# A selective scan with one scan instruction over three channel blocks of a state, and another order of work in a step

### What does this kernel compute?

```python
def step(h, inp):                       # one pixel; h is [batch, 192 channels, 16 states]
    d_t, x_t, b_t, c_t = inp
    h = jnp.exp(d_t[..., None] * A) * h + (d_t * x_t)[..., None] * b_t[:, None, :]
    y_t = jnp.einsum('bdn,bn->bd', h, c_t)
    return (h, y_t)
...
proj = seq @ W_proj.T + b_proj          # -> x_in (192), delta (192), B (16), C (16)
delta = softplus(delta + dt_bias)
y = selective_scan(x_in, delta, A, Bm, Cm, D)      # includes + x_in * D
out = y @ W_out.T + b_out
```

### What does the change do?

Four tiles get one column ahead of each channel block (393 columns instead of 392). In that column the decay is 0, the row of B is 1 and delta*u holds the state of the step before (`first_column`, on ScalarE, before each drive of VectorE). One scan over 3 x 393 columns then replaces the three of states 0, 1, 2, 4, 5, 8, 9, 10, 12, 13 and 14; state 6 and the pooled ones keep three. The decays of a pooled state may be written only after the whole scan ahead of them where that is one instruction. The order of work changes as well: projections follow the state's addition and spread on TensorE and have other positions, y is finished at position 4 instead of 3, the residuals stand at 11, 15 and 15 instead of 11, 13 and 15, the statistics at 3 of the next step instead of the end of this one, softplus at 6 instead of 4, the normalisation at 13 of the step before.

```diff
+TE = TS + 1
...
-        ISSUE = (1, 2, 3, 5, 6, 7, 9, 11, 13, 15)
+        ISSUE = (0, 1, 4, 5, 7, 8, 9, 10, 13, 14)
+
+        RESIDUAL = (11, 15, 15)
...
+        def fused(n):
+
+            return not pooled(n) and n != 6
...
@@ sync
-                        if q == 3:
+                        if q == 4:
                             store_bc(i, j + 1)
...
-                    if j == 0:
+                    if j == 1:
                         store_stat(i)
@@ tensor
                     for n in range(NST):
+                        add_state(i, *divmod(j * NST + n - BACKLOG, NST))
+                        if not pooled(n):
+                            spread(i, *divmod(j * NST + n + 1 + pooled(n + 1), NST))
                         if n in ISSUE:
                             group = ISSUE.index(n)
                             for ci in range(ND):
...
-                        add_state(i, *divmod(j * NST + n - BACKLOG, NST))
-                        if not pooled(n):
-                            spread(i, *divmod(j * NST + n + 1 + pooled(n + 1), NST))
@@ scalar
+            def first_column(i, j, n):
+
+                act.wait_ge(dub_done, at(i, j, NV, nth(n) + 1))
+                if j % STEPS == 0:
+                    a_(du[:, j % 2, :, 0], zero[:], ACT.Copy).then_inc(first_set, 1)
+                else:
+                    act.wait_ge(state_kept, i * (STEPS * NST - 1) + ((j - 1) * NST + n + 1))
+                    a_(du[:, j % 2, :, 0], state[:, n, :], ACT.Copy).then_inc(first_set, 1)
...
-                act.wait_ge(h_done, at(i, j, NST * ND, (n - 1) * ND + k + 1 + 4 * ND))
+                act.wait_ge(h_done, at(i, j, NST * ND, (n + 4) * ND if fused(n - 1) else (n + 3) * ND + k + 1))
                 a_(Db[:, k, 0:TS], delta[:, j % 2, k, :], ACT.Exp, scale=aneg[:, k, n:n + 1]).then_inc(decayp_done, 1)
...
                     for n in range(NST):
+                        if pooled(n):
+                            decay_psum(i, j, n, 1)
                         if n > 0 or j > 0:
                             keep_state(i, *divmod(j * NST + n - 1, NST))
+                        if pooled(n):
+                            decay_psum(i, j, n, 2)
+                        if n - 1 in ISSUE[:PREP]:
+                            keep(i, j + 1, ISSUE.index(n - 1))
                         if not pooled(n + 3):
-                            decays(i, *divmod(j * NST + n + 3, NST))
-                        if n == 0:
-                            normalise(i, j + 1)
-                        if n == 4:
+                            decays(i, *divmod(j * NST + n + 3, NST), 0)
+                        if not pooled(n + 3):
+                            decays(i, *divmod(j * NST + n + 3, NST), 1)
+                        if not pooled(n + 1):
+                            first_column(i, *divmod(j * NST + n + 1, NST))
+                        if not pooled(n + 3):
+                            decays(i, *divmod(j * NST + n + 3, NST), 2)
+                        if n == 6:
                             softplus(i, j + 1)
-                        if n == 8:
+                        if n == 9:
                             middle_part(i, j + 1)
+                        if n == 13:
+                            normalise(i, j + 2)
                         if pooled(n + 1):
                             decay_psum(i, j, n + 1, 0)
-                        if n + 1 in ISSUE[:PREP]:
-                            keep(i, j + 1, ISSUE.index(n + 1))
-                        if pooled(n + 1):
-                            decay_psum(i, j, n + 1, 1)
-                            decay_psum(i, j, n + 1, 2)
@@ gpsimd
-                        if n == 5:
+                        if n == 7:
                             rest_b(i, j + 1)
-                        if n == 6:
+                        if n == 8:
                             add_softplus(i, j + 1)
-                        if n == 9:
+                        if n == 10:
                             low(i, j + 1)
-                        if n == 10:
+                        if n == 11:
                             times_u(i, j + 1)
@@ vector
+                dve.wait_ge(first_set, at(i, j, NV, nth(n) + 1))
...
-                v.tensor_tensor(Db[:, :, 0:TS], du[:, j % 2], Bb[:, 0:TS].unsqueeze(1).to_broadcast([128, ND, TS]), ALU.mult).then_inc(dub_done, 1)
+                v.tensor_tensor(row.rearrange("p (k x) -> p k x", k=ND) if fused(n) else Db[:, :, 0:TE], du[:, j % 2], Bb[:, 0:TE].unsqueeze(1).to_broadcast([128, ND, TE]), ALU.mult).then_inc(dub_done, 1)
...
+                    if fused(n):
+                        v.tensor_tensor_scan(h[:, n % 4].rearrange("p k x -> p (k x)"), decay[:, nth(n) % 4].rearrange("p k x -> p (k x)"), row,
+                                             0.0, ALU.mult, ALU.add).then_inc(h_done, ND)
                     else:
-                        v.tensor_tensor_scan(h[:, n % 4, k, :], decay[:, nth(n) % 4, k, :], Db[:, k, 0:TS], start, ALU.mult, ALU.add).then_inc(h_done, 1)
+                        for k in range(ND):
+                            start = 0.0 if j == 0 else state[:, n, k:k + 1]
+                            v.tensor_tensor_scan(h[:, n % 4, k, 1:TE], decay[:, nth(n) % 4, k, 1:TE], Db[:, k, 1:TE], start, ALU.mult, ALU.add).then_inc(h_done, 1)
...
                     for n in range(NST):
                         if not pooled(n):
                             drive(i, j, n)
-                        if n == BACKLOG - 1:
+                        if n == 3:
+                            statistics(i, j - 2)
+                            if j == 1:
+                                image_statistics(i)
+                        if n == BACKLOG:
                             finish_y(i, j - 1)
-                        if n in ISSUE[PREP:]:
-                            residual(i, j - 1, ISSUE.index(n) - PREP)
+                        for k in range(ND):
+                            if n == RESIDUAL[k]:
+                                residual(i, j - 1, k)
                         scan(i, j, n)
-                    statistics(i, j - 1)
-                    if j == 0:
-                        image_statistics(i)
+            statistics(PAIRS, -2)
```

More of the change, by code:

```diff
@@ L1238, in scan_block @@
         delta = sb("delta", [128, 2, ND, TS])
-        du = sb("du", [128, 2, ND, TS])
+        du = sb("du", [128, 2, ND, TE])
         bval = sb("b", [PARTS3, TS])
         rest = sb("rest", [PARTS3, TS])
-        bcs = sb("bcs", [PARTS3, 2, TS], BF16)
+        bcs = sb("bcs", [PARTS3, 2, TE], BF16)
         crep = sb("crep", [128, CRING, CN, TS])
@@ L1245, in scan_block @@
         dubp = sb("dub_pool", [128, ND, TS])
-        decay = sb("decay", [128, 4, ND, TS])
-        h = sb("h", [128, 4, ND, TS])
+        decay = sb("decay", [128, 4, ND, TE])
+        h = sb("h", [128, 4, ND, TE])
+        zero = sb("zero", [128, ND])
         state = sb("state", [128, NST, ND])
@@ L1254, in scan_block @@
         stat = sb("stat", [128, ND, 3])
-        Db = ctx.enter_context(nc.psum_tensor("l2_psum_dub", [128, ND, 512], F32))
+        dub = ctx.enter_context(nc.psum_tensor("l2_psum_dub", [128, ND * 512], F32))
+        row = dub[:, 0:ND * TE]
+        Db = dub[:].rearrange("p (k x) -> p k x", k=ND)
         Yb = [bank(f"psum_y{k}") for k in range(ND)]
@@ L1268, in scan_block @@
         decay_done, decayp_done, dub_done, dubp_done = sem("decay"), sem("decay_psum"), sem("du_b"), sem("du_b_pool")
+        first_set = sem("first_column")
         h_done, hc_done = sem("scanned"), sem("h_c")
@@ L1271, in scan_block @@
         ys_done, out_done, stored = sem("y_plus_du"), sem("out"), sem("stored")
-        st_done, stat_done, stat_stored = sem("stats6"), sem("stat"), sem("stat_stored")
+        stat_done, stat_stored = sem("stats"), sem("stat_stored")
         block = ctx.enter_context(nc.Block())
@@ L1348, in store_stat @@
             def store_stat(i):
-                sp.wait_ge(stat_done, i + 1)
+                sp.wait_ge(stat_done, i * (STEPS + 1) + 3)
                 met()
@@ L1462, in spread @@
                 pe.wait_ge(dub_done, at(i, j, NV, nth(n) + 1))
-                mm(Bb[:, 0:TS], sel[:, n, :], bcs[:, j % 2, :], start=True, stop=True).then_inc(b_done, 1)
+                mm(Bb[:, 0:TE], sel[:, n, :], bcs[:, j % 2, :], start=True, stop=True).then_inc(b_done, 1)
             def add_state(i, j, n):
@@ L1473, in _ @@
             pe.wait_ge(consts, 16 * 9)
-            pe.wait_ge(ready, 7)
+            pe.wait_ge(ready, 12)
             for k in range(ND):
@@ L1522, in keep @@
                         act.wait_ge(split, at(i, j, 3))
-                    a_(bcs[:, j % 2, :], Pb[0:PARTS3, 0:TS], ACT.Identity, bias=b_bc[:, 0:1])
+                    a_(bcs[:, j % 2, 1:TE], Pb[0:PARTS3, 0:TS], ACT.Identity, bias=b_bc[:, 0:1])
                     a_(bval[:], Pb[0:PARTS3, 0:TS], ACT.Identity, bias=b_bc[:, 0:1]).then_inc(p_kept, 1)
@@ L1538, in middle_part, with decays @@
```

(75 more changed lines are left out.)

1 line of the change is left out of this document (removed).

### Where does the old version spend its time?

One profiled execution on the slowest core, in us unless ns is written; L12 is line 12 of the kernel. 1 busy time (PEld: TensorE's weight loads), 2 busy tenths in 40 slices (PEclk: granted clock), 3 DMA queues, 4 the chain that ended last, 5 costly groups with the idle time before them and its releaser, 6 DMA issues. The chain is left out here.

```text
span 9992.6 us, 127174 instructions
## 1 busy us (share of the span) xinstructions
PE 8306.1 (83%) x37557; PEld 5054.1 (51%) x37557; DVE 7459.1 (75%) x8825; ACT 4684.6 (47%) x9720; POOL 5005.5 (50%) x1965
## 2 busy tenths in 40 slices
PE   7999999996666664888888888888888888889999
PEld 4666666665554552444444444444444444456666
DVE  3555555555999997999999999998999999933333
ACT  1222222224555553555555555555555555534444
POOL 0000000003766664788788787887878878800000
PEclk9999999998888886999999999999989999989999
DMA  5656666563232322222222222222222222234444
GB/s 138 156 143 151 151 146 156 142 151 71 63 82 68 77 77 72 69 72 77 70 70 77 69 73 74 72 76 68 73 76 71 71 75 71 71 108 124 125 119 116
DMA packets 333310, 952.60 MB, mean 95 GB/s; under 512 B 69200, under 2 KB 201200, under 8 KB 310896
## 3 DMA queue, kind: packets, MB, share of 16 engines
q1 hardware_dynamic: 310576, 789.77, 30.9%
q0 software_dynamic: 11264, 77.21, 3.3%
q10 hardware_dynamic: 10752, 77.10, 2.3%
HBM read 778.67 MB, written 165.21 MB: 94 GB/s over the span
## 5 line engine op out<-in xcount | busy, mean ns | idle before, releaser
L1643 POOL TENSOR_TENSOR l_hc<-l_h,l_crep 128x1176 f32<-128x1176 f32 x1024 | 2737.7, 2681 | 896.9 <-DVE l_h L1682 443.3
L433 PE MATMUL l_psum_conv<-l_hi,l_toep 112*128 112x432 f16 (+8 forms) x9600 | 2587.3, 332 | 10.5 <-issue 8.2
L1470 PE MATMUL l_psum_y<-l_hc,l_ident 128*128 128x392 f32 x6168 | 2232.5, 504 | 121.6 <-DVE l_y L1688 119.3
L1682 DVE TENSOR_TENSOR_SCAN l_h<-l_decay,l_state,l_psum_dub 128x392 f32<-128x392 f32 x2016 | 1930.1, 1013 | 22.0
L1470 PEld LDWEIGHTS l_psum_y<-l_hc,l_ident 128*128 128x128 f32 x6168 | 1207.9, 198 | 1040.8 <-issue 274.5
L433 PE MATMUL l_psum_conv<-l_lo,l_toep 112*128 112x416 f16 (+5 forms) x4800 | 1591.6, 332 | 0.0
L912 POOL TENSOR_TENSOR l_acc<-l_acc,l_prod 96x1568 f32<-96x1568 f32 x224 | 1014.3, 4530 | 535.7 <-ACT l_prod L1028 520.2
L1555 ACT ACTIVATE l_decay<-l_delta,l_aneg 128x392 f32<-128x392 f32 x2313 | 1261.4, 610 | 3.2 <-POOL l_delta L1599 2.5
L433 PEld LDWEIGHTS l_psum_conv<-l_hi,l_toep 112*128 112x128 f16 x9600 | 947.6, 99 | 612.8 <-issue 17.4
L1665 DVE TENSOR_TENSOR l_psum_dub<-l_du,l_psum_b 128x1176 f32<-128x1176 f32 x768 | 1064.5, 1386 | 75.8 <-POOL l_du L1604 36.8
L389 POOL DMA_DIRECT2D l_x<-in_x x32 | 16.5, 516 | 1984.4 <-DVEq L648 1929.8
(11 more groups left out here) (227 smaller groups left out, 12468.1 us busy)
## 6 DMA issues: line engine op xcount, KB each, us to landing
l_toep<-taps_l SPq DMA_DIRECT2D x384, 645.8 KB
l_crep<-bc_seq SPq DMA_DIRECT2D x1028, 196.0 KB, 3.4
l_toep<-taps_l SPq DMA_DIRECT2D x384, 173.2 KB
l_brep<-bc_seq SPq DMA_DIRECT2D x514, 98.0 KB, 3.2
l_x<-x SPq DMA_DIRECT2D x132, 294.0 KB, 4.7
x<-l_xo SPq DMA_DIRECT2D x130, 294.0 KB, 3.5
l_x<-in_x POOLq DMA_DIRECT2D x32, 1176.0 KB, 8.4
x<-l_out ACTq DMA_DIRECT2D x32, 1176.0 KB, 8.7
```

The costliest lines, as they stand in the source:

```text
L433: last = mm(CV[j][:, i0 * B:(i0 + n) * B], rows_[:, r * PITCH:r * PITCH + OUT], img[:, p, i0 + d:i0 + d + n, c * B:(c + 1) * B], start=(d ...
L1470: last = mm(Yb[k][:, 0:TS], ident[:], hc[:, n % RING, k, :], start=(n == 0), stop=(n == NST - 1))
L1643: nc.gpsimd.tensor_tensor(hc[:, n % RING], h[:, n % 4], crep[:, q % CRING, n % CN, :].unsqueeze(1).to_broadcast([128, ND, TS]), ALU.mult). ...
L1682: v.tensor_tensor_scan(h[:, n % 4, k, :], decay[:, nth(n) % 4, k, :], Db[:, k, 0:TS], start, ALU.mult, ALU.add).then_inc(h_done, 1)
```

### How long did it take before?

| what | value |
|---|---|
| median of 3 runs | 9999.24 us (9981.26 to 10003.23) |
| the profiled execution | 9994.31 us, span 9992.6 us |
| busy over the span | PE 83%, DVE 75%, ACT 47%, POOL 50% |
| busy in 3700 to 8700 us (scan stage) | PE 3979.97, DVE 4541.82, ACT 2706.88, POOL 3951.11 of 5000 us; granted clock 0.91 |
| DVE drive, L1665, 128x1176 | 1386 ns each, x768 |
| DVE scan with a constant start, L1682, in 5000 to 6000 us | 953 ns each, x72 |
| DVE statistics: L1699 (three a step), L1700 | 548 and 1361 ns each |
| ACT decay, L1555 and L1560, one channel block | 610 and 589 ns each |
| ACT keep of a projection for delta, L1517 and L1518 | 0.59 and 0.58 us |

### What was expected?

VectorE was taken to bound the kernel: 8.1 us gained against about 10.3 us of cost, net +2.2 us a step, times 64 about +140 us, near 10,130 us. Otherwise than its rival, it expected 9,920 to 10,320 us.

### Did it help?

Run time went up by 5.0%.

The changed kernel takes 10,496.64 us (median of 4 runs, 10,492.3 to 10,502.86) against 9,997.35 us (4 runs) before on the same chip: ratio 1.0503, 95% interval 1.0484 to 1.0521, 499 us slower. The profiled execution took 10,496.62 us with a span of 10,494.9 us. Nearly all of it lies in the 64 steps of the scan stage: over eight steps, from one instruction of VectorE to its eighth recurrence, a step now takes 81.92 us on average and took 74.24 us before. That is 7.68 us more, and times 64 it is 492 us.

A forecast was written before the change was run, and what follows sets the result against it.

The forecast's parts named there:

- the wait for the last sum before y goes: Before y: finishing it one state later, its last addition first in TensorE's queue, takes away VectorE's 3.3 us wait a step.
- the residual waits of before, counted as gone: At the residuals: VectorE's earlier wait for the output projection, 1.8 us a step, is counted within the 8.1 us gain.
- residual 0: At residual 0, position 11: VectorE keeps a wait of about 1.1 us a step.
- net: Per step of 16 states: gain 8.1 us, cost about 10.3 us, net +2.2 us; slower by over 0.2% had chance 0.63.
- VectorE bounds the stage, and scans, y and residuals set a step's length: Scan stage: VectorE sets the time, busy about 68 us of a 73.8 us step and idle for 6.
- Softplus at position 6 makes VectorE wait: Before state 7's scan: ScalarE needs 8.7 us or more, VectorE arrives after 4.3; wait 4.4 us, up to 6.
- Residuals 1 and 2 back to back leave a bare wait for the projection: At position 15: projection 2 may start only after residual 1, and its six passes leave a wait of 3.1 us.
- The late y costs 1.5 us: After y: TensorE, long idle, must add state 0 and spread state 5 within one shorter scan; first column delayed; 1.5 us.
- The sum of single costs: Per step: softplus wait, residual waits and late y, sized singly, add to a cost of about 10.3 us.
- The fused scan saves 0.27 us a state: In 11 states a step: one scan of 1,179 columns saves two fixed costs and three state operands, 3.0 us in all.
- The rival of the prediction: TensorE keeps full clock, fused scan saves 0.4 us: 1 to 2 us gained a step; faster by over 0.2% had 0.31.

### Why it was slower as forecast, but over three times as much

**The main cause.** The change slows the kernel by its order of work, not by its fused scan: with three scans for each state again and everything else as changed, the kernel took 10,507 us (1.0519 of the kernel before), against 10,497 us (1.0503) with the fused scans. With softplus moved from position 6 to 8, residual 1 from 15 to 14, and y finished at 3 instead of 4, the changed kernel took 9,603 us, 0.9617 of the kernel before. Each of the three alone gave back 4.3, 2.1 and 4.3% of the kernel before's time. The extra column of each channel block and its copy by ScalarE stand in all these kernels, also in the fast one; the wait for the first column was 0.7 us a step in the changed kernel. VectorE's idle time in a step of 16 states rose from 6.3 to 16.4 us (64 steps: 650 us), while its busy time fell from 68.0 to 65.5 us (159 us).

**The steps of the prediction**, per step of 16 states:

| what was forecast | forecast, us | measured, us |
|---|---|---|
| scan: fewer fixed costs and state operands | -3.0 | -2.5 (busy time of VectorE in all) |
| the wait for the last sum before y goes | -3.3 | -3.5 |
| the residual waits of before, counted as gone | -1.8 | -1.8 |
| softplus ahead of state 7's first decay | +4.4 to 6 (4.6 in the sum) | +5.8 |
| residual 2 waits for a projection that waits for residual 1 | +3.1 | +3.8 |
| residual 0 | +1.1 | +2.0 |
| late y: spread of state 5, first column of 6 | +1.5 | +3.0 |
| spread of state 10, behind the idle time at state 7 | nothing | +0.5 |
| net | +2.2 | +7.7 |

- *VectorE bounds the stage, and scans, y and residuals set a step's length*: right. The rows above add up to the measured 7.7 us but for 0.4 us of small gaps between instructions. (The terms of the forecast lead to +140 us and 10,140 us; it wrote 10,130.)
- *Softplus at position 6 makes VectorE wait*: right in mechanism, and seen at its place: two passes of 1.17 and 1.18 us and two table loads of 1.28 us stand between scan 6 and state 7's first decay. The wait was 5.8 us, and 4.1 us with y finished at 3, beside 4.4 us for a projection in time and up to 6 for a late one in the forecast. With softplus at 8 and nothing else changed it was 0.8 us and the kernel took 10,061 us (1.0074 of the kernel before). The Trainium skill, "ScalarE: Activation LUTs", section "What ACT_TABLE_LOAD costs", states 1,283 ns for a load, and the trace agrees, 1.28 us. It adds a drain of about 1,380 ns for each switch of set; this trace doesn't show it, as the next pass starts 0.01 us after the load.
- *Residuals 1 and 2 back to back leave a bare wait for the projection*: right, but 3.8 us instead of 3.1. The forecast took 2.9 us for the six passes, the mean of before; behind the idle time they took 3.71 us at a granted clock of 0.57. With residual 1 at 14 and nothing else changed the wait was gone and the kernel took 10,281 us (1.0294).
- *The late y costs 1.5 us*: this is the step that failed. The mechanism was named (TensorE adds state 0 and spreads state 5 out of a long idle time), and its size was wrong. It costs 3.0 us directly, 2.34 us for the spread row of state 5 and 0.67 us for the first column of state 6. TensorE was idle for 8.9 us until y was finished; the passes behind it ran at a granted clock of 0.50 (1.2 of 2.4 GHz) and took 4.26 us for a state instead of 2.14, and the spread took 0.54 us instead of 0.33. From these rows, an estimate: at the full clock the spread row would have come 2.3 us earlier, which is the whole of the 2.34 us. The projection and the keep of B behind them were late too, and with them softplus. With y back at position 3 alone, state 7 waited 1.7 us less, residual 2 1.5 us less and residual 0 0.6 us less, and the kernel took 10,063 us (1.0077 of the kernel before instead of 1.0503). That is 4.3% or 6.6 us a step, where the forecast had 1.5; the difference, 5.1 us, is most of the 5.5 us by which it missed a step's length. The Trainium skill, "TensorE: Matmul & The Clock Gate", section "What's actually happening", has the idle engine go to half its clock; the trace agrees.
- *The sum of single costs*: the waits were sized one by one and with the mean of before for TensorE's passes (2.9 us for six). In the changed kernel they feed one another: the wait at state 7 left TensorE idle for 4.7 us, its next six passes took 4.1 us, and residual 0 waited 2.0 us for what came behind. With softplus moved, and nothing else, this wait was gone too. One by one the three edits gave back 10.7%, together 8.9%.
- *The fused scan saves 0.27 us a state*: the scan does (2.61 against 2.87 us), but from drive to drive it is 0.19 us. With the three positions changed as above, fusing was worth 0.6% or about 60 us (0.9676 of the kernel before without it, 0.9617 with it), not the 3.0 us a step, or 190 us, of the forecast; in the order of the change as it was, nothing that can be told.

The rival of the prediction, in which TensorE keeps its full clock and the kernel ends near 9,910 us, didn't come about; the clock went the other way (granted clock of whole steps 0.87, before 0.92).

What stays open: why the wide scan starts 0.07 us later after its drive than a narrow one, which wasn't tried. The fused scan in the old order wasn't run either, and the other moves (projections, statistics, normalisation) weren't tried one by one. All of the order together, with the three positions changed and no scan fused, is worth 3.2% (9,666 us), about 5.0 us a step; the waits of before for the last sum and for the output projection, 3.5 and 1.8 us, are about as much.

### What carries over to other kernels?

Where engines work through fixed lists, a shorter instruction on the bounding engine is worth only what the order lets through: list, for each position, when each engine gets there, and look for long work (here 4.9 us of softplus and table loads) in front of something short that the bounding engine wants next. A wait that leaves TensorE idle is to be priced twice, by itself and by the half clock at which TensorE may work afterwards (here 4.26 instead of 2.14 us for six passes after 8.9 us of idle time, but 2.24 us after 2.9 us of idle time in the kernel with y back at position 3). And when one edit changes both an instruction and an order, time them apart: here the instruction was a gain of at most 0.6% and the order a loss of over 5%, and with three positions moved the whole was a gain of 3.8%.

### What did the runs show of the hardware?

- The scan costs 2.10 ns a column and 128 ns fixed, worked out from two sizes: 953 ns for 392 columns and 2,609 ns for 1,179, both with a constant start. A start read from a tile adds 60 ns (1,013 ns). The elementwise drive of 1,179 columns takes 1,392 ns, 1.18 ns a column with its fixed cost in it, so the scan costs at least 1.8 times as much for each column. The Trainium skill, "DVE: opcode table, instruction layouts, handler registers and perf-mode slots", section "6. Datapath and trigger behaviour", says that the built-in scan runs at half throughput, and these rows are in line with it.
- GpSimd's product of h with C takes 2,472 ns after the change and took 2,680 ns before, with the same number of elements. It is as short in both kernels without fused scans (2,473 and 2,474 ns), so it doesn't come from the fused scan. The product for the drive of a pooled state, which also reads a tile of the new layout (channel blocks of 393 columns, read from the second on), went from 2,682 to 2,473 ns. The sum for delta, whose tiles kept their layout, took 2,674 ns before and takes 2,681 now, and the product of delta and u, whose output alone moved, 2,733 and 2,672. That points to the layout of the inputs; it was not tried by itself.
- TensorE's clock differs after idle times of nearly the same length: after 2.88 us idle the output projection ran at a granted clock of 0.57 (3.71 us) in the changed kernel, and after 2.89 us idle in the kernel with y at position 3 the same six passes ran at 1.00 and took 2.24 us.
